# Audio tower block on one core: one written order per engine for the whole program, and the scan's input in PSUM in all four groups

**Profiler page.** One profiled execution on the slowest core, in us unless ns is written; L12 is line 12 of the kernel. 1 busy time (PEld: TensorE's weight loads), 2 busy tenths in 40 slices (PEclk: granted clock), 3 DMA queues, 4 the chain that ended last, 5 costly groups with the idle time before them and its releaser, 6 DMA issues.

```text
span 807.1 us, 13017 instructions
## 1 busy us (share of the span) xinstructions
PE 676.5 (84%) x4642; PEld 464.6 (58%) x4642; DVE 595.6 (74%) x1158; ACT 390.8 (48%) x662; POOL 319.0 (40%) x388
## 2 busy tenths in 40 slices
PE   2866699689789997679799988799799988959984
PEld 1655458678345774359455765478358645725542
DVE  3488564866497679876788879967773997479994
ACT  3176375253755524344757334446763334374521
POOL 5033113211164955542158936552334241234431
PEclk9989599879799989699899989999999999989996
DMA  6033320200000000000000000000000000000000
GB/s 205 1 135 125 131 78 15 79 1 15 1 13 2 14 1 2 13 3 13 21 14 1 14 1 1 1 2 1 21 1 1 1 2 1 1 21 0 1 1 20
DMA packets 8942, 19.60 MB, mean 24 GB/s; under 512 B 2056, under 2 KB 4776, under 8 KB 8112
## 3 DMA queue, kind: packets, MB, share of 16 engines
q1 hardware_dynamic: 7152, 15.63, 5.6%
q10 hardware_dynamic: 1728, 3.15, 1.3%
HBM read 17.20 MB, written 1.57 MB: 23 GB/s over the span
## 4 chain that ended last, share of the span: by engine, by line
PE 55%; DVE 23%; issue 10%; ACT 7%; POOL 4%; DMA 1%; DVEq 0%; SPq 0%; POOLq 0%; ACTq 0%
PE ps L869 5%; DVE scan_arena L1659 5%; PE ps L873 5%; PE ps L872 5%; PE ps L870 5%; PE ps L871 5%; PE ps L1180 4%; PE ps L1132 3%; PE ps L1107 3%; PE ps L1123 2%; PE ps L1094 2%; POOL scan_arena L575 2%; DVE ps L1649 2%; PE ps L975 2%; DVE t_mx L1470 2%
## 5 line engine op out<-in xcount | busy, mean ns | idle before, releaser
L575 POOL TENSOR_TENSOR scan_arena<-scan_arena,s_x 128x512 f32<-128x512 f32 x96 | 133.1, 1386 | 137.9 <-ACT scan_arena L792 137.9
L782 ACT ACTIVATE scan_arena<-s_dt,a_all 128x512 f32<-128x512 f32 x96 | 68.7, 719 | 95.0 <-DVE scan_arena L1659 94.6
L869 PE MATMUL ps<-x_h,sw_h 128*128 128x512 f16 x192 | 77.4, 403 | 21.3 <-DVE scan_arena L1659 8.6
L1659 DVE TENSOR_TENSOR_SCAN scan_arena<-scan_arena 128x512 f32<-128x512 f32 x48 | 80.4, 1675 | 1.0
L870 PE MATMUL ps<-x_l,sw_h 128*128 128x512 f16 x192 | 76.9, 401 | 0.0
L871 PE MATMUL ps<-x_h,sw_l 128*128 128x512 f16 x192 | 76.5, 398 | 0.0
L872 PE MATMUL ps<-x_d,sw_d 128*128 128x512 f16 x192 | 76.3, 397 | 0.0
L873 PE MATMUL ps<-x_e,sw_d 128*128 128x512 f16 x192 | 76.0, 396 | 0.0
L1667 DVE SCALAR_TENSOR_TENSOR scan_arena<-ps,scan_arena 128x512 f32<-128x512 f32 x96 | 65.8, 685 | 8.8 <-PE ps L873 7.0
L567 POOL TENSOR_TENSOR scan_arena<-scan_arena 128x512 f32<-128x512 f32 x44 | 59.6, 1355 | 29.2 <-DVE scan_arena L1667 28.8
L792 ACT ACTIVATE scan_arena<-scan_arena 128x512 f32<-128x512 f32 x96 | 60.1, 629 | 2.1
(11 more groups left out here) (299 smaller groups left out, 1827.7 us busy)
## 6 DMA issues: line engine op xcount, KB each, us to landing
scan_arena<-in_w_scan_dram SPq DMA_DIRECT2D x5, 1280.0 KB
x_raw<-in_x_t_dram ACTq DMA_DIRECT2D x12, 256.0 KB, 2.6
scan_arena<-in_w_exp_dram SPq DMA_DIRECT2D x3, 768.0 KB
w<-in_w_dram SPq DMA_DIRECT2D x1, 1728.0 KB
out_dram<-scan_arena SPq DMA_DIRECT2D x8, 192.0 KB, 2.0
scan_arena<-in_w_att_dram SPq DMA_DIRECT2D x1, 1152.0 KB
scan_arena<-in_w_att_dram SPq DMA_DIRECT2D x1, 576.0 KB
s_dt<-in_x_t_dram SPq DMA_DIRECT2D x2, 256.0 KB, 5.8
```

The costliest lines, as they stand in the source:

```text
L575: tt(s_w[:, i % NW, :], s_w[:, i % NW, :], s_x[:, i // N1, :], ALU.mult).then_inc(s_wxs.sem, 1)
L782: act(s_a[:, i % NA_, :], s_dt[:, i // N1, :], ACT.Exp, scale=a_all[:, i:i + 1]).then_inc(s_as.sem, 1)
L869: mm(o, a[0], b[0], start=True, stop=False)
L1659: e.tensor_tensor_scan(s_h[:, i % NH, :], s_a[:, i % NA_, :], scan_in(g, i), 0.0, ALU.mult, ALU.add).then_inc(s_hs.sem, 1)
```

**Old kernel.**

| what | value |
|---|---|
| median of 3 runs | 807.42 us (807.39 to 810.54) |
| the profiled execution's own time | 808.8 us |
| its span in the profile | 807.1 us, 13017 instructions |
| TensorE busy | 676.5 us, 84% |
| VectorE busy | 595.6 us, 74% |
| ScalarE busy | 390.8 us, 48% |
| GpSimd busy | 319.0 us, 40% |
| chain that ended last | PE 55%, DVE 23%, issue 10%, ACT 7%, POOL 4% |
| starts of the 48 scans of groups 0 and 1, first and last | 222.0 and 535.5 us |
| starts of the 48 scans of groups 2 and 3, first and last | 578.2 and 783.6 us |

**Computes.**

```python
h = h + _L0_ffn_ref(_layernorm(h), ...)
x = _layernorm(h)
delta = jax.nn.softplus(x @ W_delta.T + delta_bias)
B_sel = (x @ W_B.T).reshape(B, Lx, Dx, Nx)
C_sel = (x @ W_C.T).reshape(B, Lx, Dx, Nx)
dA = delta[..., None] * A
A_bar = jnp.exp(dA)
B_bar = (A_bar - 1.0) / dA * delta[..., None] * B_sel
Bx = B_bar * x[..., None]
# step over time: h = a_t * h + bx_t ; y_t = sum_n(h * c_t)
```

**Change tried.**

`input_in_psum` is now true for every group, so `scan_in` returns the B product's bank for groups 0 and 1 too, and two waits in the other engines' programs (shown below the diff, unchanged) take their other branch there. `ORDER` holds one string for each engine rather than one for each stage, and `program` runs a thread through all four groups without the stage's end. The turns are listed anew for all four engines.

```diff
         def input_in_psum(g):
-            return g >= G - 2
+            return True
...
         ORDER = {
-            'POOL': [
-                'A20',
-                'M2 A4 M A2 M A4 M3 A6 M2',
-                'M2 S3 A S A S3 A S16 A S A M A M S2 A S2 A S5 A2 S4 M3 S A S A S5 A S4 A3 S2 M2 S',
...
-            ],
+            'POOL': (
+                'A21 M3 A8 M A M A2 M A M2 A5 M2 S2 M3 S2 A4 S5 A3 S7 A S6 M2 S4 A S5 A2 S4 A2 S5 M3 S6 A2 S2 A2 S3 M2 S6 '
...
+            ),
-            'PE': [
-                'A58',
-                ('A2 M2 A M4 A3 M2 A2 M5 A2 M10 A M A M5 A4 M A M2 A M A M2 A2 M A2 M6 A3 M5 A7 M5 A3 M A3 M2 A M4 A5 M2 A2 M '
-                 'A7 M11 A3'),
...
+            'PE': (
+                'A63 M7 A2 M4 A M5 A2 M A M A2 M A M5 A5 M3 A2 M3 A M6 A M4 A2 M3 A2 M5 A9 M4 A M A2 M A2 M2 A M A4 M5 A3 M '
+                'A6 M2 A M6 A M3 S2 A6 S A M3 S M4 S2 A M4 A S2 M6 A M A S M S M A S M A S M A M A S M2 S M S2 M3 S2 M2 S3 M '
...
         def program(engine, attention, middle, scan, setup=None):
-            for s, turns in enumerate(ORDER[engine]):
-                running = {}
-                if s < G:
-                    running['A'] = attention(s)
-                if 0 <= s - 1 < G:
-                    running['M'] = middle(s - 1)
-                if s >= 2:
-                    running['S'] = scan(s - 2)
...
-                for thread in running.values():
-                    assert next(thread, "end") == "end"
+            def groups(thread, n):
+                for g in range(n):
+                    yield
+                    yield from thread(g)
+            running = {'A': groups(attention, G), 'M': groups(middle, G), 'S': groups(scan, G)}
+            if setup:
+                running['W'] = groups(setup, 2)
+            for thread in running.values():
+                next(thread)
+            for turn in ORDER[engine].split():
+                for _ in range(int(turn[1:] or 1)):
+                    next(running[turn[0]], None)
...
```

More of the change, by code:

```diff
@@ L286, in tower @@
         ORDER = {
-            'POOL': [
[6 rows of a table removed]
-            ],
-            'ACT': [
[8 rows of a table removed]
-            ],
[13 rows of a table removed]
-            ],
-            'DVE': [
[13 rows of a table removed]
-            ],
+            'POOL': (
+                'A21 M3 A8 M A M A2 M A M2 A5 M2 S2 M3 S2 A4 S5 A3 S7 A S6 M2 S4 A S5 A2 S4 A2 S5 M3 S6 A2 S2 A2 S3 M2 S6 '
+                'M3 A4 S2 A S6 A S A3 S M S3 M S14 A S3 A S3 M S2 M S2 M S3 A S4 A S2 M2 S M3 S13 M2 S4 M S5 M2 S5 M2 S29'
+            ),
+            'ACT': (
[6 rows of a table added]
+            ),
[9 rows of a table added]
+            ),
+            'DVE': (
[10 rows of a table added]
+            ),
         }
         def program(engine, attention, middle, scan, setup=None):
-            for s, turns in enumerate(ORDER[engine]):
-                running = {}
-                if s < G:
-                    running['A'] = attention(s)
-                if 0 <= s - 1 < G:
-                    running['M'] = middle(s - 1)
-                if s >= 2:
-                    running['S'] = scan(s - 2)
-                if setup and s < 2:
-                    running['W'] = setup(s)
-                for thread in running.values():
[L349 to L353, removed]
-                    assert next(thread, "end") == "end"
+            def groups(thread, n):
[10 more added lines that the diff above has]
+                    next(running[turn[0]], None)
+            for thread in running.values():
+                for _ in thread:
+                    pass
         D_STAGE, landed = [], [0, 0]
```

**Predicted.** The prediction took TensorE to bound most of the span, with VectorE as full or fuller where groups 0 and 1 are scanned. It summed 807.4 - 12 (shorter scans) - 5 (stage ends) + 2 (added wait) = 792 us, range 779 to 806.

**After the run.** The kernel now needs 1.8% less time.

| what | before | after |
|---|---|---|
| median of 4 runs | 807.86 us (807.39 to 810.54) | 794.21 us (793.53 to 794.49) |
| ratio, 95% interval | | 0.9823 (0.980 to 0.985) |
| span of the profiled execution | 807.1 us | 791.8 us |
| VectorE busy | 595.6 us | 575.8 us |
| GpSimd busy | 319.0 us | 303.3 us |

The kernel became 13.6 us faster.

The account below looks back on a forecast made before the run.

Parts of the forecast that it names:

- The excess of the SBUF scans vanishes: Groups 0 and 1: the 48 scans reading SBUF drop from 80.4 to 58.6 us, 21.8 us less on VectorE.
- VectorE is as full as TensorE or fuller: Where groups 0 and 1 are scanned: VectorE busy 18.14 of 20 us against TensorE's 16.32 in one stretch; TensorE then waits.
- 12 us of the excess lie on the path: Scans of groups 0 and 1: of VectorE's 21.8 us saving, some 12 us shorten the kernel's time.
- The new order lets the next stage's work fill a stage's end: At four stage ends, next-stage work fills TensorE's idle time, 6.2 of 20 us around the last; 5 us gained in all.
- The wait that is added: Groups 0 and 1: the next B product waits for the scan, not only its input; 2 us lost in dense stretches.
- a loop of 4.0 us: Groups 0 and 1: five matmuls, scan input and scan take 4.0 us, fitting scan starts 6.7 us apart on average.
- The strongest way to the other side: Waiting instructions block engine queues; each of 48 tiles loses 0.3 us net on TensorE, about 812 us; slower by over 0.5%: 0.10.

**Why the prediction of 792 us came out near 794.2.**

**The main cause.** The kernel became 13.6 us faster because the scan's input in PSUM ended a mutual exclusion between VectorE and GpSimd, in orders of issue (the new ones; the old are those of the kernel before) that let TensorE carry the wait which the move adds. A scan with both inputs in SBUF and a GpSimd instruction that reads SBUF shut each other out, and one of them waits, mostly the one that starts second. In the kernel before this stretched 26 of the 48 scans of groups 0 and 1, up to 6.25 us for one that takes 1.22. With the input in PSUM no scan is stretched: the 48 go from 80.4 to 58.4 us. At equal orders and equal waits, moving the input was worth 13.7 us in the old orders and 14.6 us in the new. The new orders are the condition for it: they make nearly free the wait that the move brings with it, since the B product's bank is now held until the scan has ended. That wait alone cost 12.5 us in the old orders and 2.3 us in the new. With the input moved and the old orders kept, the kernel took 807.4 us: VectorE had 18.0 us less to do while groups 0 and 1 were scanned and stood idle 14.9 us more. With both, TensorE's idle time there fell from 31.7 to 14.8 us.

The Trainium skill, page "SBUF — State Buffer", sections "Who interferes with whom" and "Summary: rules for kernel authors", states that a VectorE instruction with two SBUF inputs contends with a GpSimd instruction that reads SBUF, and that the second to issue blocks until the first has finished. The trace agrees in the main, in both directions: scans stretched by what was left of GpSimd's work, and GpSimd products at 2.2 us instead of 1.27 when a scan had begun 0.1 us before them. It differs in the three longest scans of the kernel before (4.50, 4.93 and 6.25 us): 11 GpSimd instructions that began while the scan was already waiting went ahead of it. VectorE's scan input and product with C, with one tensor read from PSUM and one from SBUF, were not stretched before or after (the scan input took 0.69 to 0.76 us), which is what the page says of instructions with at most one SBUF input.

**Point by point.**

- *The excess of the SBUF scans vanishes, 21.8 us less on VectorE.* Right: 22.0 us less (80.4 to 58.4). With the input put back into SBUF in the last two groups as well, scans and GpSimd products were stretched there too, so it is the operand's place and not what else those groups do.
- *VectorE is as full as TensorE or fuller where groups 0 and 1 are scanned.* This was read from one stretch of 20 us (300 to 320 us: VectorE 18.1, TensorE 16.3) and does not hold for the whole: from the first to the last scan start of the two groups TensorE was busy 236.5 of 268.2 us and VectorE 224.1. So less work on VectorE need not give time by itself.
- *12 us of the excess lie on the path.* Near: 13.7 to 14.6 us. It includes that the buffer of the GpSimd product comes free at the scan's input rather than at the scan's end; this part was not measured by itself. The prediction counted VectorE's side alone; the GpSimd products of these groups went from 72.1 to 61.1 us as well.
- *The new order lets the next stage's work fill a stage's end, 5 us.* This step failed. From the last scan of one group to the first of the next it took 45.3, 42.7 and 39.4 us before and 46.3, 43.2 and 38.9 us after, and TensorE's idle time in these three stretches together was 20.8 us before and 21.4 after. With the new orders alone the kernel took 806.9 us, a ratio of 0.9975 with an interval that reaches 1.0004. The stretch that the forecast went by, 560 to 580 us with 6.2 us of idle TensorE, is the end of the fourth of six stages, not the last such end. Whether the freed turns had no work that was ready, or were not listed so as to use it, is not shown. What the orders give lies inside the groups' scans: they carry the longer hold of the bank.
- *The wait that is added costs 2 us.* Measured in the new orders, 2.3 us with some 3 either way, which agrees; in the old, 12.5 us. The argument was an average: a loop of 4.0 us fits in scans that start 6.7 us apart. That average counts the pause between the two groups; within a group it is 5.8 us, and the starts are not even, with 13 of the 46 steps under 4.0 us. TensorE's queue is in order, and a B product that is issued before its scan has ended holds up attention and middle work behind it: with the wait in the old orders TensorE idled 33.1 us for the scan, against none for that reason before. An average says that a loop can fit, and only the order of issue says whether it does. The price in the new orders came out as forecast without an argument that could tell them from the old; that is luck.
- *The strongest way to the other side, that loop as the cause of a loss.* It is what the old orders do: with the added wait and nothing else the ratio was 1.0155, three executions of 818.8 to 826.8 us. The new orders avoid it.

The sum was near the result since two terms that were off stood against each other, which is luck too: -12 -5 +2 = -15 was forecast; the steps measured -2 for the orders alone, +2.3 for the wait in them and -14.6 for the operand, -14.3 together.

What stays open is how the new orders hide the wait. With the input moved and the old orders kept, issuing TensorE's blocked products up to two turns later, and nothing else, did not do it: its idle time for the scan fell from 24.1 to 8.1 us, VectorE's wait for those products rose from 12.3 to 21.3 us, and the time stayed at 809.8 us. The new orders move the turns of all four engines, and which engine's matter most was not tried.

**What to carry to other kernels.**

If the same VectorE instruction has one length with a source in PSUM and a scattered, longer one with both sources in SBUF, lay it beside GpSimd's timeline: a PSUM operand may remove the stretch, at the price that the bank is held longer. Such a move and the order of issue have to be changed and judged together, since each alone can show nothing (ratios of 0.9985 and 0.9975 here, both with intervals over 1) while both give 1.8%. Where a change lengthens the hold of a buffer, measure that wait alone first: it is one line, and here it showed the price of 12.5 us that an average of the spacing had put at 2.

**What the runs showed of the hardware.**

- A VectorE scan that is shut out does not always get its turn between two GpSimd instructions that follow one another closely. In the kernel before, the scan that began at 459.95 us waited through six GpSimd instructions that read SBUF, one running and five that began later, up to 465.1 us, and ended 1.1 us after that. Eleven GpSimd instructions went ahead of a waiting scan in this way, in three scans; 17 others that began while a scan of groups 0 and 1 was stretched waited for it instead, as the sum at 445.09 us, which took 2.15 us. What decides it is open.
- The GpSimd memsets of 0.10 us (L577 before), which read nothing, stayed at 0.10 to 0.12 us beside scans with two SBUF sources.
- The granted clock of TensorE differs from run to run of one kernel, and the time with it: the kernel before took 807.3 us at a mean granted clock of 0.926 and 811.2 us at 0.919, and the kernel with the input moved and the old orders kept 804.3 us at 0.921 and 813.5 us at 0.905. The profiled execution of this one is the latter, so its span of 811.7 us lies above its median of 807.4 us.
